# A recommendation tower with gathered embeddings: two pieces of pairs a tile, split tables' rests in PSUM, early hot rows on two engines, three field slots, a last tile in quarters

## The chip, the cores and the metric

The kernel runs on one core of one Trainium2 chip. The metric is the device time of one launch in microseconds: 411.83 us, the median of three runs (410.06 to 412.24).

## The reference, cut to what matters

The batch has 2048 samples and 32 categorical fields. Each field has its own table with 16 columns: 1000 rows (six fields), 1250 rows (five), 12500 rows (ten) or 125000 rows (eleven).

```
e = jnp.stack([tbl_0[ids[:, 0]], ..., tbl_31[ids[:, 31]]], axis=1)   # 2048 x 32 x 16
z = jnp.sum(e[:, row, :] * e[:, col, :], axis=2)     # all 496 pairs row < col
h = jnp.concatenate([z, dense_ctx], axis=1)          # 2048 x 512, 16 dense columns
h = jnp.maximum(h @ W_top1 + b_top1, 0.0)            # 512 -> 512
h = jnp.maximum(h @ W_top2 + b_top2, 0.0)            # 512 -> 256
y = h @ W_top3                                       # 256 -> 1
```

Everything is float32.

## The kernel before, in words

The batch is cut into 16 tiles of 128 samples, one sample a partition; two tiles are a half (HALF = 256 samples, eight halves). The fields are reordered by table size, and fetched in two ways.

**Looked up.** 15 fields (all of 1000 rows, all of 1250, and four of 12500; the three "kinds", of which the last, LAST, has 10 blocks a field) come from tables held in SBUF. A one-hot matrix ("hot") is made for each half from the row numbers ("wide", a row of numbers sent to all partitions by a DMA), and TensorE multiplies it with the table (`look_up`, L571, 186 matmuls a tile) into PSUM (rows_ps, one bank for each of four groups). A float32 table is first split into three bfloat16 parts: ScalarE casts the high part (`parts ... 0`, L363), VectorE subtracts it (the rest, L449), ScalarE casts the middle part (L357), VectorE subtracts that (the low part, L458). In `select` VectorE multiplies the looked-up rows with a mask (picked, L479) and sums over the positions (L488) into emb. Hot rows of half 0 are made on VectorE (`first_one_hots`, L467, one instruction a block); of half 1 the two small kinds too, while LAST's ten blocks are made on ScalarE in two steps (distance, L285, and one_hot, L293), as all later halves are. ScalarE goes through a list of such steps, STEPS, of which each iteration of its main loop runs one half.

**Gathered.** The other 17 fields are fetched by indirect DMAs that GpSimd issues, one a field and tile (L273), into one of SLOTS = 4 slots of emb. GpSimd waits for a slot until the multiplications of the tile four before it are done.

**Pairs.** When a tile's gathers have landed and its selections are done, ScalarE copies the fields into PSUM (emb_ps, L311) and extends emb to a ring of 48 fields (L312): `spread`. VectorE then makes the 496 pair products as circular distances 1 to 16 between the PSUM copy and the shifted ring: PIECES = 4 pieces of four distances (L509, L514 for half of distance 16), each into one of three prod buffers, each followed later by a sum over 16 columns into z (L524). VectorE's order for a tile is: `select` of the next tile, then four multiplications with the four sums woven in (L509, L509, L524, L509, L524, L509, L514, L524, L524).

**Tower.** In iteration t TensorE transposes the sums of tile t - 1 (`transpose`, L586), looks up tile t + 2, and runs for a half, in even iterations the first layer (L642) and in odd ones the second layer (L653) and the output (L664). ScalarE's iteration t is, in its own order: copy the transposed sums (zT, L320), three hot steps, `spread(t + 1)`, more hot steps, and in even iterations the four relus of the first layer (L333) among them, in odd ones the relus of the second layer (L341). The first layer's matmuls for m = 2 and 3 wait for the relus of m = 0 and 1, since they share two PSUM banks. SyncE loads the row numbers of half h (`load_wide`) and the dense columns; the load for half h + 1 stands behind the dense loads of half h, which wait for transposes.

**Last tile.** Its pieces 0 and 2 are not summed on VectorE but on TensorE: `summed` (L582) adds 16 strided planes of prod by 16 matmuls with the identity. The three prod buffers are all in use, so piece 3's multiplication waits until TensorE has finished piece 0. TensorE's order there is: second layer and output of the half of tiles 12 and 13, first layer of tile 14, `summed` piece 0, second layer and output of tile 14, then pieces 1, 2 and 3 each followed by its part of the first layer (L624), and the second layer and output of tile 15.

## Time and profile before

| | before |
|---|---|
| median of three runs | 411.83 us (410.06 to 412.24) |
| the profiled execution: its own time | 412.14 us |
| its span in the trace | 410.3 us |
| VectorE busy | 354.8 us, 86% |
| TensorE busy, mean granted clock | 317.1 us, 77%; 0.892 of full |
| GpSimd busy | 271.9 us, 66% |
| ScalarE busy | 265.5 us, 65% |

1.84 us of the profiled execution's own time lie outside its span. Busy time is an instruction's own duration. GpSimd's 66% is low only because the 0.30 us between two of its gathers are not counted as busy. Rows of the trace are in us from the span's start; durations of neighbouring VectorE instructions overlap by about 0.1 us, so sums over several instructions are taken from start to start.

### The profile page before, as it was taken

The page shows a single profiled execution, that of the slowest core. Times are in us where ns is not written, and L with a number is a line of the kernel's source. Part 1 is how long each engine was busy: PE and PEld are TensorE (multiplying, and loading weights), DVE is VectorE, ACT ScalarE, POOL GpSimd, SP SyncE. Part 2 cuts the span into 40 slices and gives each one's busy share as a digit, 9 for nine tenths or more (in the row PEclk, how much of TensorE's full clock was granted, in tenths as well). Part 3 has the DMA queues.
Part 4 walks back from the last instruction along what each step waited for, and adds up shares of the span by engine and source line. Part 5 has one row for each costly group of instructions (what it writes and reads, how often), then busy time and mean ns, then how long its engine had stood idle before and what let it go on. Part 6 is the DMA issues. An engine that isn't in the chain of part 4 may idle for free.

```text
span 410.3 us, 8535 instructions
## 1 busy us (share of the span) xinstructions
PE 317.1 (77%) x3598; PEld 296.8 (72%) x3598; DVE 354.8 (86%) x312; ACT 265.5 (65%) x280; POOL 271.9 (66%) x276
## 2 busy tenths in 40 slices
PE   0229920991999699969996999697969996758996
PEld 0229920991989598959896989697968995546996
DVE  4798994089999999999999999999999999999040
ACT  2464809999699859986998699859993021121112
POOL 5789777777777777777777777777777777600000
PEclk9999975797799979997999799979996999575999
DMA  7877100110311030113011300130101100100000
GB/s 185 260 204 252 10 7 7 9 10 6 105 7 11 6 105 8 10 9 105 6 11 7 106 8 10 7 106 6 11 6 10 8 8 6 8 0 0 2 1 1
DMA packets 17519, 16.89 MB, mean 41 GB/s; under 512 B 9964, under 2 KB 15196, under 8 KB 17482
## 3 DMA queue, kind: packets, MB, share of 16 engines
q1 hardware_dynamic: 8499, 14.04, 11.2%
q0 software_dynamic: 8704, 2.25, 7.1%
q8 instruction: 28, 0.46, 0.5%
q10 hardware_dynamic: 279, 0.07, 0.1%
q14 instruction: 9, 0.07, 0.1%
HBM read 16.27 MB, written 0.07 MB: 40 GB/s over the span
## 4 chain that ended last, share of the span: by engine, by line
DVE 60%; issue 12%; POOL 11%; PE 11%; ACT 3%; DMA 1%; DVEq 0%; ACTq 0%
DVE prod L509 28%; DVE z L524 22%; POOL emb L273 11%; DVE emb L488 5%; DVE picked L479 5%; PE rows_ps L571 3%; PE mlp_ps L653 3%; PE emb_ps L582 2%; PE mlp_ps L582 2%; ACT hot L293 1%; DVE prod L514 1%; PE mlp_ps L642 1%; ACT hot L285 1%; PE rows_ps L624 1%; DMA emb<-table,ids_all 1%
## 5 line engine op out<-in xcount | busy, mean ns | idle before, releaser
L273 POOL DMA_INDIRECT emb<-table,ids_all x255 | 240.8, 944 | 77.7 <-issue 77.7
L571 PE MATMUL rows_ps<-parts,hot 125*128 125x160 bf16 (+2 forms) x2976 | 188.6, 232 | 46.0 <-ACT hot L293 19.0
L571 PEld LDWEIGHTS rows_ps<-parts,hot 125*128 125x128 bf16 x2976 | 186.4, 106 | 47.2 <-ACT hot L293 19.3
L509 DVE TENSOR_TENSOR prod<-emb_ps,emb 128x2048 f32<-128x2048 f32 x64 | 135.9, 2144 | 12.2 <-PE emb_ps L582 12.2
L524 DVE TENSOR_REDUCE z<-prod 128x128 f32<-128x2048 f32 (+1 forms) x62 | 135.4, 2204 | 0.0
L285 ACT ACTIVATE hot<-wide,const 125x1024 bf16<-125x1024 f16 (+2 forms) x94 | 111.5, 1222 | 19.5 <-DMA wide<-numbers_dram 19.5
L293 ACT ACTIVATE hot<-hot,const 125x2048 bf16<-125x2048 bf16 (+2 forms) x59 | 103.7, 1779 | 0.1
L642 PE MATMUL mlp_ps<-zT,w_sb 128*128 128x256 f32 (+1 forms) x256 | 60.0, 392 | 7.4 <-ACT h L333 6.8
L642 PEld LDWEIGHTS mlp_ps<-zT,w_sb 128*128 128x128 f32 x256 | 48.5, 203 | 16.7 <-ACT h L333 9.2
L479 DVE TENSOR_TENSOR picked<-rows_ps,mask 128x384 f32<-128x384 f32 (+1 forms) x64 | 29.4, 516 | 17.8 <-PE rows_ps L571 17.7
L273 POOL DMA_INDIRECT emb<-table,ids_first x17 | 30.8, 1813 | 7.2 <-issue 4.9
L653 PE MATMUL mlp_ps<-h,w_sb 128*128 128x256 f32 (+1 forms) x144 | 32.6, 384 | 1.3 <-ACT zT L320 0.8
L311 ACT COPY emb_ps<-emb 128x512 f32<-128x512 f32 x16 | 9.3, 584 | 32.8 <-DMA emb<-table,ids_all 27.8
L653 PEld LDWEIGHTS mlp_ps<-h,w_sb 128*128 128x128 f32 x144 | 26.6, 205 | 5.3 <-issue 1.1
L488 DVE TENSOR_REDUCE emb<-picked 128x96 f32<-128x384 f32 (+1 forms) x64 | 28.8, 510 | 0.0
L586 PE MATMUL mlp_ps<-ident,z 128*128 128x128 f32 x61 | 12.9, 347 | 18.3 <-issue 18.1
L333 ACT ACTIVATE h<-mlp_ps,b_sb 128x256 f32<-128x256 f32 (+1 forms) x32 | 14.3, 449 | 18.8 <-PE mlp_ps L642 18.8
L664 PEld LDWEIGHTS mlp_ps<-w_sb,h 128*128 128x128 f32 x64 | 10.0, 236 | 21.1 <-issue 17.7
L664 PE MATMUL mlp_ps<-w_sb,h 128*128 128x1 f32 x64 | 10.6, 284 | 18.1 <-ACT h L341 18.1
L586 PEld LDWEIGHTS mlp_ps<-ident,z 128*128 128x128 f32 x61 | 8.7, 178 | 21.1 <-issue 20.8
L341 ACT ACTIVATE h<-mlp_ps,b_sb 128x256 f32<-128x256 f32 (+1 forms) x18 | 7.5, 447 | 15.1 <-PE mlp_ps L653 15.1
L320 ACT COPY zT<-mlp_ps 128x512 f32<-128x512 f32 x15 | 8.6, 574 | 9.4 <-PE mlp_ps L586 9.4
(42 smaller groups left out, 101.2 us busy)
## 6 DMA issues: line engine op xcount, KB each, us to landing
wide<-numbers_dram SPq DMA_DIRECT2D x8, 960.0 KB
emb<-table,ids_all POOLq DMA_INDIRECT x255, 2.3
prod<-tables SPq DMA_DIRECT2D x3, 700.0 KB
w_sb<-w SPq DMA_DIRECT2D x1, 1024.0 KB, 5.3
zT<-tables SPq DMA_DIRECT2D x1, 700.0 KB
w_sb<-w SPq DMA_DIRECT2D x1, 512.0 KB, 6.3
w_sb<-tables SPq DMA_DIRECT2D x1, 350.0 KB
h<-tables SPq DMA_DIRECT2D x1, 336.0 KB
```

The costliest lines, as they stand in the source:

```text
L273: nc.gpsimd.indirect_dma_start(emb[:, s, f * D:(f + 1) * D], None, gathered_tables[f - LOOKED], bass.IndirectOffsetOnAxis(ap=at, axis=0)). ...
L285: nc.scalar.activation(hot_of(n, half % 2, a), wide_of(n, half % 2), ACT.Abs, bias=const[0:k.rows, k.number + a:k.number + a + 1]).then_in ...
L293: nc.scalar.activation(blocks, blocks, ACT.Relu, bias=const[0:k.rows, 0:1], scale=-1.0).then_inc(hot_made[n], lot.stop - lot.start)
L479: nc.vector.tensor_tensor(picked[g][:, :, :].rearrange("p (f d) a -> p f d a", d=D), rows_ps[g][:, 0:(end - f) * D * k.inner].rearrange("p ...
L488: nc.vector.reduce_sum(emb[:, s, (first + f) * D:(first + end) * D], picked[g][:, :, :], AX_X).then_inc(selected, 1)
L509: last = nc.vector.tensor_tensor(o[:, 0:count * F * D].rearrange("p (r x) -> p r x", r=count), here[:, :].unsqueeze(1).to_broadcast([P, co ...
L524: nc.vector.reduce_sum(z[:, s, piece * P:piece * P + count], prod[:, number % PROD_BUFFERS, 0:count * D].rearrange("p (q d) -> p q d", d=D ...
L571: last = nc.tensor.matmul(rows_ps[g][:, (f - first) * k.inner * D:(f - first + 1) * k.inner * D], hot[n][0:k.rows, half % 2, a, f * HALF + ...
L586: return nc.tensor.matmul(out_ps, z[:, tile % SLOTS, c * P:(c + 1) * P], ident[:, :], start=True, stop=True, is_transpose=True)
L642: last = nc.tensor.matmul(mlp_ps[m % 2][:, cols], w1_sb[:, c, m * P:(m + 1) * P], zT[:, tile // 2 % 2, c, cols], start=(c == 0), stop=(c = ...
L653: last = nc.tensor.matmul(mlp_ps[m % 2][:, cols], w2_sb[:, c, m * P:(m + 1) * P], h1[:, c, cols], start=(c == 0), stop=(c == K2 - 1))
L664: last = nc.tensor.matmul(y_ps[:, t:t + 1], h2[:, c, cols.start + t * P:cols.start + (t + 1) * P], w3_sb[:, c:c + 1], start=(c == 0), stop ...
```

## The change

1. `pairs`: two pieces of eight distances a tile in place of four of four; both multiplications come first, then both sums. The kernel has one prod of four quarters, no rotating buffers. The next tile's multiplication waits for the tile's sums.
2. emb has three slots in place of four; z has two in place of four, so a tile's sums wait for the transpose of two tiles before, and dense loads wait for it too. SyncE's order puts `load_wide(h)` before the dense loads of tiles 2h - 4 and 2h - 3.
3. The split of the tables goes by ten units (the two small kinds, and each of the four LAST tables in two halves) in place of six. The rest is written to PSUM (`split_ps`, the banks of emb_ps and mlp_ps in turn), and the low part is the PSUM rest minus the middle part. ScalarE makes a unit's middle part before it waits for the next table.
4. Hot rows: of half 0, LAST's blocks are made by VectorE for tile 0 first (ten instructions on half the columns, during the split) and for tile 1 behind the split. Of half 1, six of LAST's ten blocks are made by VectorE (EARLY_BLOCKS) before `select(0)`, four remain for ScalarE, all of them before `spread(1)`.
5. `select` works by kind: three masks and three sums in place of four and four; LAST's two banks are read by one instruction.
6. Last tile: four quarters in prod; only quarter 0 is summed on TensorE, quarters 1 to 3 on VectorE, and the multiplication of quarter 3 waits for nothing of TensorE.
7. TensorE's order at the end: second layer and output of tiles 12 and 13 in iteration 14, ahead of the transpose of tile 14; quarter 0 of the last tile before tile 14's first layer. ScalarE's order follows.

```diff
-SLOTS = 4
-PIECES = 4
-PROD_BUFFERS = 3
-PLAIN = ((0, False), (1, False), (2, False), (3, False))
-ALTERNATING = ((0, True), (1, False), (2, True), (3, False))
...
+SLOTS = 3
+SUM_SLOTS = 2
+PIECES = 2
+QUARTERS = 4
+EARLY_BLOCKS = 6
...
+    QUARTER = [list(range(4 * q + 1, min(4 * q + 5, F // 2))) for q in range(QUARTERS)]
+    PIECE = [QUARTER[0] + QUARTER[1], QUARTER[2] + QUARTER[3]]
...
+        rows_in, scaled_rows = z_flat[:, 0:HALF].bitcast(I32), z_flat[:, HALF:2 * HALF]
+        numbers = z_flat[:, 2 * HALF:2 * HALF + HALF // 2].bitcast(F16)
...
+        raw = [h1[:, :, :].rearrange("p m n -> p (m n)"), w2_sb[:, :, :].rearrange("p m n -> p (m n)"), prod_flat]
+        tables, units = [], []
         for n, k in enumerate(kinds):
-            lot = k.fields if k.outer * k.inner < P // 2 else 1
-            tables += [(n, slice(f * k.outer, (f + lot) * k.outer)) for f in range(0, k.fields, lot)]
+            field = k.outer * k.inner * D
+            lot = k.fields if n < LAST else 1
+            for f in range(0, k.fields, lot):
+                half = lot * field // (1 if n < LAST else 2)
+                units += [(len(tables), n, c, half // 2) for c in range(f * field, (f + lot) * field, half)]
+                tables.append((n, slice(f * field, (f + lot) * field)))
...
+        emb_ps = psum("emb_ps", [P, 2, F * D])
+        mlp_ps = psum("mlp_ps", [P, 2, 2 * HALF])
+        late_ps = psum("late_ps", [P, 2, 512])
+        rows_ps = [psum(f"rows_ps_{k.name}", [P, 512]) for k in kinds[:LAST]]
...
+        def split_ps(u):
+            n, width = units[u][1], units[u][3]
+            return (emb_ps, mlp_ps)[u % 2][0:kinds[n].rows, :, 0:width]
...
+            s = tile % SUM_SLOTS
+            if tile >= SUM_SLOTS:
+                sp.wait_ge(transposed, tile - SUM_SLOTS + 1)
...
-                for tile in (2 * half, 2 * half + 1):
-                    sp.wait_ge(transposed, tile - SLOTS + 1)
+                for tile in range(max(2 * half - 4, SUM_SLOTS), 2 * half - 2):
                     load_dense(sp, tile)
+            for tile in range(2 * HALVES - 4, LAST_TILE + 1):
+                load_dense(sp, tile)
...
+                act.wait_ge(dist_made[n], (k.outer * (half - 1) - EARLY_BLOCKS if n == LAST else k.outer * (half - 2))
+                            + lot.stop)
...
+            def middle(u):
+                act.wait_ge(rest_made, u + 1)
+                nc.scalar.copy(part_of(u, 1), split_ps(u)).then_inc(middle_made, 1)
             act.wait_ge(numbers_made, 1)
-            act.dma_start(numbers_dram, numbers[:, :]).then_inc(numbers_stored, 16)
-            for i, (n, lot) in enumerate(tables):
-                act.wait_ge(tables_loaded[i], 32)
-                nc.scalar.copy(parts[n][0:kinds[n].rows, lot, 0, :], raw_of(n, lot)).then_inc(high_made, 1)
-                if i:
-                    middle(i - 1)
-            middle(len(tables) - 1)
-            ONE = len([x for x in STEPS if x[1] == LAST])
-            hot_steps(1, 0, 2)
+            act.dma_start(numbers_dram, numbers).then_inc(numbers_stored, 16)
+            for u in range(len(units)):
+                if u and units[u][0] != units[u - 1][0]:
+                    middle(u - 1)
+                    high(u)
+                else:
+                    high(u)
+                    if u:
+                        middle(u - 1)
+            middle(len(units) - 1)
...
+            ONE = [i for i, (step, n, at) in enumerate(STEPS) if n == LAST and (
+                at if step == "distance" else at.start) >= EARLY_BLOCKS]
+            for i in ONE[0:2]:
+                hot_steps(1, i, i + 1)
             spread(0)
-            hot_steps(1, 2, 8)
+            for i in ONE[2:]:
+                hot_steps(1, i, i + 1)
             spread(1)
-            hot_steps(1, 8, ONE)
...
-                    layers_end(t // 2 - 1)
+                    copy_end_sums(0)
                     for m in range(K2):
                         first_relu(t // 2, m)
-                    copy_end_sums(0)
                     layers_end(t // 2)
...
+            def rest(u):
+                dve.wait_ge(high_made, u + 1)
+                if u >= 2:
+                    dve.wait_ge(low_made, u - 1)
+                nc.vector.tensor_tensor(split_ps(u), unit_of(raw[units[u][1]], u), part_of(u, 0),
+                                        ALU.subtract).then_inc(rest_made, 1)
+            def low(u):
+                dve.wait_ge(middle_made, u + 1)
+                nc.vector.tensor_tensor(part_of(u, 2), split_ps(u), part_of(u, 1), ALU.subtract).then_inc(low_made, 1)
             def split_tables():
+                for u in range(len(units)):
+                    rest(u)
+                    if u:
+                        low(u - 1)
+                    if u == KINDS - 1:
                         first_one_hots(0, range(LAST))
-                    if i == KINDS:
-                        first_one_hots(0, [LAST])
-                    if i:
-                        n, lot = tables[i - 1]
-                        dve.wait_ge(middle_made, i)
-                        nc.vector.tensor_tensor(parts[n][0:kinds[n].rows, lot, 2, :], raw_of(n, lot),
-                                                parts[n][0:kinds[n].rows, lot, 1, :],
-                                                ALU.subtract).then_inc(low_made, 1)
-            def first_one_hots(half, some):
+                    if u == KINDS + 1:
+                        first_tile_hots(0)
+                low(len(units) - 1)
+                first_tile_hots(1)
+            def first_tile_hots(tile):
+                k = kinds[LAST]
+                dve.wait_ge(wide_loaded[0], 16)
+                for a in range(k.outer):
+                    hot_rows, rows = [x.rearrange("p (f i n) -> p f i n", i=TILES, n=P)[:, :, tile, :]
+                                      for x in (hot_of(LAST, 0, a), wide_of(LAST, 0))]
+                    nc.vector.tensor_scalar(hot_rows, rows, const[0:k.rows, k.number + a:k.number + a + 1], 0.0,
+                                            ALU.add, ALU.is_equal).then_inc(hot_made[LAST] if tile else hot_first, 1)
...
+            def reduce(tile, first_quarter, quarters):
+                s, first = tile % SUM_SLOTS, first_quarter * P
+                end = min(first + quarters * P, PAIRS)
+                nc.vector.reduce_sum(
+                    z[:, s, first:end], prod_flat[:, first * D:end * D].rearrange("p (q d) -> p q d", d=D),
+                    AX_X).then_inc(reduced, 1)
             def pairs(tile):
                 dve.wait_ge(emb_ready, 2 * (tile + 1))
-                if tile >= SLOTS:
-                    dve.wait_ge(transposed, tile - SLOTS + 1)
-                multiply(tile, 0)
-                for at in range(1, PIECES):
-                    multiply(tile, at)
-                    reduce(tile, at - 1)
-                    if tile == 0 and at == 1:
-                        select(1)
-                reduce(tile, PIECES - 1)
+                if tile:
+                    dve.wait_ge(reduced, PIECES * tile)
+                for piece in range(PIECES):
+                    multiply(tile, PIECE[piece], 2 * piece)
+                if tile == 0:
+                    select(1)
+                if tile >= SUM_SLOTS:
+                    dve.wait_ge(transposed, tile - SUM_SLOTS + 1)
+                for piece in range(PIECES):
+                    dve.wait_ge(multiplied, PIECES * tile + piece + 1)
+                    reduce(tile, 2 * piece, 2)
+            def last_pairs():
+                tile, before = LAST_TILE, PIECES * LAST_TILE
+                dve.wait_ge(emb_ready, 2 * (tile + 1))
+                dve.wait_ge(reduced, before)
+                multiply(tile, QUARTER[0], 0)
+                multiply(tile, QUARTER[1], 1)
+                multiply(tile, QUARTER[2], 2)
+                dve.wait_ge(transposed, tile - SUM_SLOTS + 1)
+                dve.wait_ge(multiplied, before + 2)
+                reduce(tile, 1, 1)
+                multiply(tile, QUARTER[3], 3)
+                for q in (2, 3):
+                    dve.wait_ge(multiplied, before + q + 1)
+                    reduce(tile, q, 1)
...
+            first_one_hots(1, [LAST], EARLY_BLOCKS)
             select(0)
             first_one_hots(1, range(LAST))
-            for tile in range(LAST_TILE + 1):
-                if 0 < tile < LAST_TILE:
+            for tile in range(LAST_TILE):
+                if tile:
                     select(tile + 1)
                 pairs(tile)
+            last_pairs()
...
+                    if tile == 0 and n == LAST:
+                        pe.wait_ge(hot_first, k.outer)
+                    else:
+                        pe.wait_ge(hot_made[n], k.outer * (half + 1))
+                    pe.wait_ge(masked[n], tile)
...
+                    if t == LAST_TILE - 1:
+                        second_layer(t // 2 - 1, t)
+                        output(t // 2 - 1)
+                elif 3 <= t < LAST_TILE:
+                    second_layer(t // 2 - 1, t)
                     output(t // 2 - 1)
+            end_transpose(0)
             first_layer(len(TURNS) - 2)
-            end_transpose(0)
-            second_layer(len(TURNS) - 2)
+            second_layer(len(TURNS) - 2, LAST_TILE)
             output(len(TURNS) - 2)
-            for at in range(1, PIECES):
-                end_transpose(at)
-                end_first_layer(at - 1)
-            end_first_layer(PIECES - 1)
-            second_layer(len(TURNS) - 1)
+            end_first_layer(0)
+            for q in range(1, QUARTERS):
+                end_transpose(q)
+                end_first_layer(q)
...
```

## Rows read from the trace of the kernel before

**Rows 1.** The page, part 1: busy time of each engine, share, instructions.
```profile
PE 317.1 (77%) x3598; PEld 296.8 (72%) x3598; DVE 354.8 (86%) x312; ACT 265.5 (65%) x280; POOL 271.9 (66%) x276
```

**Rows 2.** Waits: engine, line, releaser: us in total, times, longest.
```profile
POOL emb L273 <- issue: 82.6, 271, 0.3
ACT emb_ps L311 <- DMA emb<-table,ids_all: 27.8, 4, 9.7
...
DVE picked L479 <- PE rows_ps L571: 17.7, 3, 12.8
...
DVE prod L509 <- PE emb_ps L582: 12.2, 1, 12.2
```

**Rows 3.** Timeline of GpSimd, tile 0: start, us, what, idle before.
```profile
2.79 1.08 POOL L273 DMA_INDIRECT emb<-table,ids_first  x1 [2.35 <-DMA ids_first<-ids]
...
14.87 2.25 POOL L273 DMA_INDIRECT emb<-table,ids_first  x1 [0.30 <-issue]
...
26.10 1.28 POOL L273 DMA_INDIRECT emb<-table,ids_first  x1 [0.30 <-issue]
27.68 10.81 POOL L273 DMA_INDIRECT emb<-table,ids_first  x1 [0.30 <-issue]
```

**Rows 4.** Line L273, tiles 1 to 15: ns min/median/max, first, last start.
```profile
L273 POOL DMA_INDIRECT emb<-table,ids_all x255: 940/944/1117, 38.8 to 356.1; - x128
```

**Rows 5.** Timeline of VectorE, the split of the tables and the first pairs.
```profile
23.21 4.04 DVE L467 TENSOR_SCALAR hot<-wide,const 125x1024 bf16<-125x1024 f16 x10
27.18 1.82 DVE L458 TENSOR_TENSOR parts<-prod,parts 125x1600 bf16<-125x1600 f32 x1
...
44.70 4.48 DVE L509 TENSOR_TENSOR prod<-emb_ps,emb 128x2048 f32<-128x2048 f32 x2
```

**Rows 6.** Timeline of VectorE, one tile in the middle.
```profile
287.46 1.82 DVE L479 TENSOR_TENSOR picked<-rows_ps,mask 128x384 f32<-128x384 f32 x4
...
290.92 4.48 DVE L509 TENSOR_TENSOR prod<-emb_ps,emb 128x2048 f32<-128x2048 f32 x2
...
308.01 1.82 DVE L479 TENSOR_TENSOR picked<-rows_ps,mask 128x384 f32<-128x384 f32 x4
```

**Rows 7.** Timeline of TensorE: tile 2's lookup of LAST, and tile 13's whole lookup.
```profile
72.29 10.90 PE L571 MATMUL rows_ps<-parts,hot 125*128 125x160 bf16 x120 [18.02 <-ACT hot L293]
...
290.16 10.59 PE L571 MATMUL rows_ps<-parts,hot 125*128 125x64 bf16 x186
```

**Rows 8.** Timeline of ScalarE: from a spread to its iteration's last hot rows.
```profile
295.29 0.59 ACT L311 COPY emb_ps<-emb 128x512 f32<-128x512 f32 x1
...
308.47 2.62 ACT L293 ACTIVATE hot<-hot,const 125x1280 bf16<-125x1280 bf16 x2
```

**Rows 9.** Timeline of ScalarE: the last spread and the relus behind it.
```profile
358.50 0.59 ACT L311 COPY emb_ps<-emb 128x512 f32<-128x512 f32 x1 [7.48 <-DMA emb<-table,ids_all]
...
359.33 0.83 ACT L333 ACTIVATE h<-mlp_ps,b_sb 128x256 f32<-128x256 f32 x2
```

**Rows 10.** Timeline of TensorE: the layers of tiles 12 and 13.
```profile
351.07 6.77 PE L642 MATMUL mlp_ps<-zT,w_sb 128*128 128x256 f32 x16 [0.68 <-ACT zT L320]
359.85 5.41 PE L642 MATMUL mlp_ps<-zT,w_sb 128*128 128x256 f32 x16 [2.01 <-ACT h L333]
...
371.72 6.67 PE L653 MATMUL mlp_ps<-h,w_sb 128*128 128x256 f32 x16 [0.77 <-ACT zT L320]
```

**Rows 11.** The chain that ended last, its end: start, us, what.
```profile
380.07 3.68 PE mlp_ps L642 x32
383.75 6.99 PE emb_ps L582 x32
390.74 1.80 PE mlp_ps L653 x16
...
393.82 0.89 PE rows_ps L624 x8
...
403.85 0.69 ACT h L333 x3
```

More of the change, by code:

```diff
@@ L84, in dlrm_tower @@
                 STEPS += [("distance", n, a) for a in range(lots[i + 1].start + 1, lots[i + 1].stop)]
-    def number_of(tile, at):
-        return PIECES * tile + at
-    def reduced_up_to(tile, at):
-        return sum(not on_pe for t in range(tile) for _, on_pe in PLANS[t]) + sum(
-            not on_pe for _, on_pe in PLANS[tile][:at + 1])
     with ExitStack() as ctx:
@@ L463, in first_one_hots @@
+            def first_one_hots(half, some, most=P):
                 dve.wait_ge(wide_loaded[half], 16)
@@ L465, in first_one_hots @@
                     k = kinds[n]
-                    for a in range(k.outer):
+                    for a in range(min(k.outer, most)):
                         nc.vector.tensor_scalar(hot_of(n, half, a), wide_of(n, half),
@@ L560, in look_up, with summed @@
                 half, i = tile // 2, tile % 2
[L561 to L565 removed]
+                for n, k in enumerate(kinds):
+                    if tile == 0 and n == LAST:
[3 more added lines that the diff above has]
+                    pe.wait_ge(masked[n], tile)
+                    width = k.inner * D
+                    for f in range(k.fields):
                         if tile == 0:
[L567 to L568 removed]
+                            last_unit = max(u for u, (_, m, c, _) in enumerate(units)
+                                            if m == n and c < (f + 1) * k.outer * width)
+                            pe.wait_ge(low_made, last_unit + 1)
                         for a in range(k.outer):
+                            c = (f * k.outer + a) * width
                             for part in range(3):
                                 last = nc.tensor.matmul(
[L572 removed]
+                                    rows_of(n, f),
                                     hot[n][0:k.rows, half % 2, a, f * HALF + i * P:f * HALF + (i + 1) * P],
[L574 removed]
+                                    parts[n][0:k.rows, part, c:c + width],
                                     start=(a == 0 and part == 0), stop=(a == k.outer - 1 and part == 2))
[L576 to L580 removed]
+                    last.then_inc(looked_up[n], 1)
+            def summed(out_ps, q):
+                planes = prod[:, q, :].rearrange("p (q d) -> p d q", d=D)
                 for d in range(D):
@@ L755 @@
             [np.asarray(inputs[f"tbl_{f}"]).reshape(k.rows, k.outer, k.inner, D).transpose(0, 1, 3, 2).reshape(
-                k.rows, k.outer, D * k.inner) for f in order[k.first:k.first + k.fields]], axis=1))
+                k.rows, -1) for f in order[k.first:k.first + k.fields]], axis=1))
         for k in kinds]
```

251 lines of the change are left out of this document (96 added, 155 removed).

## The prediction

> **What bounds the kernel now.** I read the busy shares first, then the waits, then the timelines of the start, of one middle tile and of the end. VectorE is busy 354.8 of 410.3 us [rows 1], so it looks like the bound. The waits say where it stands still: 17.7 us for looked-up rows, nearly all at tile 2, and 12.2 us for TensorE at the last tile [rows 2]. Beside it stands an engine whose share of 66% hides its state: GpSimd waited for nothing but its own issue, never over 0.3 us at a time [rows 2]. It issues 272 gathers back to back from the start to 356.1 us [rows 4]; with 0.944 us each and 0.30 between, a tile takes it 17 x 1.247 = 21.2 us. A VectorE tile takes 20.55 us: 3.46 of select (290.92 - 287.46) and 17.09 of pairs (308.01 - 290.92) [rows 6]. So GpSimd is the slower of the two. VectorE starts its tiles so late that the gathers keep ahead of it, but the lead shrinks: the last gathers are copied at 358.50, after ScalarE waited 7.48 us for them [rows 9]. A gain on VectorE alone will run into that.
>
> GpSimd's own loss is at the start. Tile 0's 17 gathers begin at 2.8 and ought to end at 2.8 + 21.2 = 24.0 [rows 3]; the last of them begins at 27.68 and takes 10.81 us, to 38.49 [rows 3]. It sits there exactly while VectorE runs six subtractions of the split with both inputs in SBUF, one behind the other from 27.18 on [rows 5]. Loss: 38.5 - 24.0 = 14.5 us, and it shifts every later gather. With one operand in PSUM (masks, pair products) VectorE does not disturb it: the 255 later gathers never take over 1.117 us [rows 4].
>
> **The change part by part.**
>
> *Split through PSUM.* The low subtraction now reads PSUM and SBUF; by rows 4 it leaves GpSimd alone. The rest still reads two SBUF operands (ten of them, at most 0.9 us each, half of a 1600-column one of 1.82 [rows 5]), but no two stand side by side. A gather that meets such an instruction waits until it ends: 2.25 us in place of 0.94 beside a 1600-column one [rows 3]. Ten rests of 0.9 us over about 21 us catch a gather's start with chance 0.43 for 0.45 us on average, 0.19 us each; 17 starts, 3.3 us. In a layout of both queues I get only 1.3, so I take 2.3. The one-hot rows are fast single-input instructions: a gather that runs beside ten of them in a row takes 1.28 in place of 0.94 [rows 3, 5], 0.34 more. The change has 34 of them in place of 18, some 12 us of VectorE, beside ten gathers: 10 x 0.2 (for half-length ones a smaller step) = 2.0. With 0.7 for the first microseconds, which stay, GpSimd loses 5.0 in place of 14.5. All gathers come 9.5 us earlier; bounds 4 (the ten one-hots and rests hold GpSimd as the six subtractions did) and 12.
>
> The Trainium skill, "SBUF — State Buffer", section "SBUF: two separate sides", speaks against this part: VectorE in a two-port mode, too, takes the port pair that it shares with GpSimd as an exclusive lock for the whole instruction, and one-hot rows are of that kind, which the change adds. Rows 3 and 5 agree in the mechanism and give the price, 0.34 us a gather; that a hold goes on through six instructions (10.81 us) is more than the section's per-instruction lock would give (a gather of under 3 us).
>
> *Start of VectorE.* First pairs were at 44.70 [rows 5]. Added before them: six blocks of half 1 at 0.40 (2.4, from 4.04 for ten), 20 half-size instructions for ten full ones (1.4), eight more split instructions at 0.07 (0.6) and drains, because each rest waits for the low just before it (0.5); a wait of 1.3 us for tile 0's lookup is covered by the added work. First pairs at 48. Then tile 0 (17 us) and two selects. The 12.8 us of waiting for tile 2's lookup goes: TensorE stood 18.02 us for ScalarE's hot rows, which stood behind the spread of tile 1 [rows 7], and only four blocks are left for ScalarE, about 8 us, done before that spread. Tile 1's pairs, at 85.4 before, come at 72.5.
>
> *Fewer instructions a tile.* Start-to-start cost over the column time is 0.06 us; six instructions fewer make 0.36, a tile takes 20.2 in place of 20.55. The order of work costs nothing; the waits it adds have select (3.4 us) or the second multiplication between them and what they wait for.
>
> *Three slots.* GpSimd waits for the multiplications of the tile three before. For tile 4 it is ready at about 92 us, and tile 1's multiplications end at 72.5 + 8.5 = 81: 11 us of slack, growing by 1 us a tile. Nothing. *z in two slots*: a tile's sums want a transpose that is over by some 15 us. Nothing. *Row numbers loaded earlier*: ends ScalarE's waits for them, off the path.
>
> *Which engine then sets the pace.* VectorE would begin the last tile at 72.5 + 14 x 20.2 - 3.4 = 352. The last gathers are copied at 358.5 - 9.5 = 349.0. ScalarE now stands at every spread and its hot rows follow it: the iteration's last hot rows end 311.0 - 295.3 = 15.7 us after the spread [rows 8], the lookup behind them (8.5 us of the 10.59 [rows 7]) and the rest of a select (2.4) make a tile's pairs start at least 26.6 us after the spread of the tile before, that is at 314 for tile 13; VectorE by its own pace is there at 315. No loss, but no slack.
>
> *The end.* What sets it is the last spread, since ScalarE's four relus of tiles 12 and 13 stand behind it, and VectorE needs to be at the last tile only by 363. After the spread at 349.0: the first relu ends 1.3 later [rows 9], and the matmuls of m = 2 start (359.85 - 358.50 = 1.35 [rows 10]); m = 2 and 3 take 6.77 at a clock that has fallen to 1.2 GHz for lack of work, as they did at 351.07, rather than 5.41 [rows 10]; 0.65 for the relu; second layer 3.7 at 2.4 GHz (half of 6.67 [rows 10], since TensorE has then been at work for 7 us), relu 0.65, output 1.0: 349.0 + 14.1 = 363.1. From there TensorE's chain: transpose 0.6, quarter 0 summed 6.99, tile 14's first layer 3.68, relu 0.45, second layer 1.80, relu 0.54, output 0.58, quarter 0's part of the first layer 0.89, three times (transpose 0.13, copy 0.43, first layer 0.89) = 4.35, and the last relus to the end 410.3 - 403.85 = 6.45: together 26.3, each of these matmuls as in the chain's end [rows 11]. The second `summed` of 7 us is gone, and VectorE's quarters are summed 15 us after 352, at 367, well before they are wanted. Span 363.1 + 26.3 = 389.4; plus 1.84 outside it = 391.2, against 412.14 of the profiled execution. The median of the three runs is 0.3 lower: 391.
>
> So of 21 us, 9.5 come from the gathers, and the rest from the end, where 51.8 us behind the last spread (410.3 - 358.5) become 40.4. The 13 us gained at tile 2 buy nothing by themselves: with tile 1 still at 85.4, the last tile would begin at 365 and cost 2 us.
>
> **Rivals.**
>
> *The gathers are not relieved.* If the rests hold GpSimd through the lows and one-hots between them, its loss stays near 14.5 us. For it: the 10.81 us is one hold across six instructions. Against it: the gather beside ten one-hots took 1.28. Then 391 + 5.5 to 9.5 = 396.5 to 400.5.
>
> *More than forecast.* GpSimd loses nothing but 2 us and the layers of tiles 12 and 13 run at the clock of 5.41: 391 - 3 - 1.4 = 386 to 387; the second layer at 2.4 GHz is in the sum already. If that layer stays at 1.2 GHz, 394.
>
> *TensorE becomes the bound, slower than before.* ScalarE's standing at the spreads opens gaps in TensorE's work, its clock falls to 1.2 GHz in more stretches, and its 33.5 us of work for two tiles (two lookups 21.2, layers and transposes 12.3) grow. It has 42.5 us (two gather tiles). It decides from 27% of the work at half clock, and is slower than before from 45.5 us for two tiles, 36%: seven pairs of tiles x 3 us = 21, 412 and more. Against it: the mean clock before is 0.89 with gaps of the same kind, and the lookups keep 10.59.
>
> *The change doesn't do what it says at the last tile*: if the PE chain waits for VectorE there, at most the 4 us between 367 and what TensorE has by then: within the range.
>
> **How the numbers follow.** Forecast (gathers 7 to 12 us earlier, end chain as summed) 0.66: 391, own range 386 to 395. Gathers not relieved or the end longer 0.20: 396 to 401. More gain 0.06: 384 to 386. TensorE bound or another loss of the whole gain 0.05; no change 0.03. Range 384.5 to 399.5. A difference under 0.5% is about what a measurement of this kernel can't tell from none. Faster 0.92, same 0.03, slower 0.05.
>
> **What would show it.** Gathers: the last gather of tile 0 ends near 28 in place of 38.5, and the last spread stands near 349, behind a wait for gathers. Start: no wait over 2 us for tile 2's lookup; tile 1's pairs at 72 to 74. Pace: VectorE tiles of 20.2 with idle time only late. End: 40 us between the last spread and the end, one block of `summed`, no wait of VectorE for TensorE. Wrong it would be if some gathers still take over 3 us at the start, if GpSimd shows waits for multiplications (three slots), or if VectorE waits for lookups in the middle.

## The result, and the profile after

| | before | changed |
|---|---|---|
| median | 410.94 us, 4 runs | 388.73 us, 4 runs (388.13 to 389.77) |
| the profiled execution: its own time, span | 412.14, 410.3 us | 388.25, 386.4 us |
| ratio | | 0.9465, 95% interval 0.9418 to 0.9513 |

Forecast were 391 us and a range of 384.5 to 399.5. The first rows of the changed kernel are those that answer to [rows 1, 2]: busy time by engine, and the waits (engine, line, releaser: us in total, times, longest).

```profile
PE 303.0 (78%) x3567; PEld 284.8 (74%) x3567; DVE 356.4 (92%) x245; ACT 255.1 (66%) x279; POOL 260.0 (67%) x276
...
POOL emb L274 <- issue: 82.6, 271, 0.3
ACT emb_ps L312 <- DMA emb<-table,ids_all: 38.8, 9, 13.6
...
PEld mlp_ps L676 <- ACT h L333: 12.3, 2, 9.9
```

VectorE's two long waits of before are not in the list any more. GpSimd still waits for nothing but its own issue, so three slots hold nothing up, and ScalarE waits longer for gathers than before, 13.6 us at one spread. The chain of work that ended last, in shares of the span, goes through VectorE in the kernel before and through the gathers in the changed one (first line before, second changed):

```profile
DVE 60%; issue 12%; POOL 11%; PE 11%; ACT 3%; DMA 1%; DVEq 0%; ACTq 0%
```

```profile
POOL 67%; issue 22%; PE 8%; ACT 1%; DMA 1%; POOLq 0%
```

The gathers' start, which answers to [rows 3, 4] (start, us, engine, line, what): the last gather of tile 0, the first of tile 1, and the two that took longest.

```profile
23.52 0.94 POOL L274 DMA_INDIRECT emb<-table,ids_first  x1 [0.30 <-issue]
24.77 0.94 POOL L274 DMA_INDIRECT emb<-table,ids_all  x1 [0.30 <-issue]
...
31.02 1.69 POOL L274 DMA_INDIRECT emb<-table,ids_all  x1 [0.31 <-issue]
...
35.65 1.69 POOL L274 DMA_INDIRECT emb<-table,ids_all  x1 [0.30 <-issue]
```

Tile 0's gathers end at 24.5 in place of 38.5. VectorE's start and the middle and the end of its work, which answer to [rows 5, 6]: two pieces make one group "x2" here, their sums another.

```profile
49.09 8.21 DVE L526 TENSOR_TENSOR prod<-emb_ps,emb 128x4096 f32<-128x4096 f32 x2
...
72.61 8.20 DVE L526 TENSOR_TENSOR prod<-emb_ps,emb 128x4096 f32<-128x4096 f32 x2
...
335.00 8.20 DVE L526 TENSOR_TENSOR prod<-emb_ps,emb 128x4096 f32<-128x4096 f32 x2
...
343.46 8.46 DVE L539 TENSOR_REDUCE z<-prod 128x256 f32<-128x4096 f32 x2
352.02 6.69 DVE L526 TENSOR_TENSOR prod<-emb_ps,emb 128x2048 f32<-128x2048 f32 x3
```

Tile 1's pairs begin at 72.61, tile 14's at 335.00: 262.4 us for 13 tiles, 20.18 each. The last tile begins at 352.02.

The end, which answers to [rows 9 to 11]: ScalarE's last spread and the relus behind it, then TensorE.

```profile
347.22 0.59 ACT L312 COPY emb_ps<-emb 128x512 f32<-128x512 f32 x1 [13.61 <-DMA emb<-table,ids_all]
347.74 0.40 ACT L313 COPY emb<-emb 128x256 f32<-128x256 f32 x1
348.05 0.83 ACT L333 ACTIVATE h<-mlp_ps,b_sb 128x256 f32<-128x256 f32 x2
```

```profile
348.57 5.18 PE L676 MATMUL mlp_ps<-zT,w_sb 128*128 128x256 f32 x16 [9.50 <-ACT h L333]
354.32 3.72 PE L687 MATMUL mlp_ps<-h,w_sb 128*128 128x256 f32 x16 [0.56 <-ACT h L333]
358.69 1.02 PE L698 MATMUL mlp_ps<-w_sb,h 128*128 128x1 f32 x8 [0.66 <-ACT h L341]
359.58 0.63 PE L624 MATMUL mlp_ps<-ident,z 128*128 128x128 f32 x4
360.05 7.12 PE L620 MATMUL emb_ps<-ident,prod 128*128 128x128 f32 x32
367.01 3.74 PE L676 MATMUL mlp_ps<-zT,w_sb 128*128 128x128 f32 x32
```

TensorE stands 9.50 us for a relu that ScalarE could have made, had it not stood at the spread. The spread is 11.3 us earlier than in [rows 9], and the end follows it by 386.4 - 347.2 = 39.2 us in place of 51.8.

### The profile page after: what moved, and what is told of

Its sections match the earlier page's. It is cut to its first block, busy times and chain, and to the rows that moved or that the text cites. A ratio compares the mean times of both kernels' runs of the same rounds, so it can differ in the third digit from the quotient of the medians.

```text
span 386.4 us, 8377 instructions
## 1 busy us (share of the span) xinstructions
PE 303.0 (78%) x3567; PEld 284.8 (74%) x3567; DVE 356.4 (92%) x245; ACT 255.1 (66%) x279; POOL 260.0 (67%) x276
## 4 chain that ended last, share of the span: by engine, by line
POOL 67%; issue 22%; PE 8%; ACT 1%; DMA 1%; POOLq 0%
POOL emb L274 67%; PE mlp_ps L676 2%; PE mlp_ps L687 2%; PE emb_ps L620 2%; DMA emb<-table,ids_all 1%; PE rows_ps L658 1%; ACT h L333 1%; PE mlp_ps L698 1%; DMA ids_first<-ids 0%; PE late_ps L658 0%; ACT h L341 0%; POOLq L75 0%; ACT zT L325 0%; PE mlp_ps L624 0%; ACT emb L313 0%
## 5 line engine op out<-in xcount | busy, mean ns | idle before, releaser
L609 PE MATMUL late_ps<-parts,hot 125*128 125x160 bf16 x1920 | 139.5, 236 | 7.9 <-DVE hot L484 4.5
L609 PEld LDWEIGHTS late_ps<-parts,hot 125*128 125x128 bf16 x1920 | 136.2, 99 | 8.8 <-DVE hot L484 4.7
L539 DVE TENSOR_REDUCE z<-prod 128x256 f32<-128x4096 f32 (+3 forms) x33 | 133.3, 4075 | 0.0
L526 DVE TENSOR_TENSOR prod<-emb_ps,emb 128x4096 f32<-128x4096 f32 (+3 forms) x34 | 131.4, 3902 | 0.1
L609 PE MATMUL rows_ps<-parts,hot 125*128 125x64 bf16 (+1 forms) x1056 | 49.6, 221 | 24.7 <-DVE hot L492 17.8
L609 PEld LDWEIGHTS rows_ps<-parts,hot 125*128 125x128 bf16 x1056 | 48.4, 115 | 26.1 <-DVE hot L492 17.8
L687 PEld LDWEIGHTS mlp_ps<-h,w_sb 128*128 128x128 f32 x144 | 24.5, 190 | 4.9 <-ACT h L333 2.4
L333 ACT ACTIVATE h<-mlp_ps,b_sb 128x256 f32<-128x256 f32 (+1 forms) x32 | 14.4, 453 | 20.6 <-PE mlp_ps L676 20.6
L515 DVE TENSOR_REDUCE emb<-picked 128x96 f32<-128x384 f32 (+2 forms) x48 | 27.7, 626 | 0.0
L274 POOL DMA_INDIRECT emb<-table,ids_first x17 | 16.9, 993 | 7.1 <-issue 4.9
L506 DVE TENSOR_TENSOR picked<-rows_ps,mask 128x384 f32<-128x384 f32 (+1 forms) x32 | 16.3, 545 | 0.0
```

The costliest lines, as they stand in the source:

```text
L274: nc.gpsimd.indirect_dma_start(emb[:, s, f * D:(f + 1) * D], None, gathered_tables[f - LOOKED], bass.IndirectOffsetOnAxis(ap=at, axis=0)). ...
L333: nc.scalar.activation(h1[:, m, cols], source, ACT.Relu, bias=b1_sb[:, m:m + 1]).then_inc(h1_relu, 1)
L515: nc.vector.reduce_sum(emb[:, s, k.first * D:(k.first + k.fields) * D], picked[n][:, :, :], AX_X).then_inc(selected, 1)
L526: last = nc.vector.tensor_tensor(o[:, 0:count * F * D].rearrange("p (r x) -> p r x", r=count), here.unsqueeze(1).to_broadcast([P, count, F ...
L539: nc.vector.reduce_sum(z[:, s, first:end], prod_flat[:, first * D:end * D].rearrange("p (q d) -> p q d", d=D), AX_X).then_inc(reduced, 1)
L609: last = nc.tensor.matmul(rows_of(n, f), hot[n][0:k.rows, half % 2, a, f * HALF + i * P:f * HALF + (i + 1) * P], parts[n][0:k.rows, part, ...
```

## The experiments

All times are medians, spans are of the profiled execution, and unless said otherwise "later" and "more" are against the changed kernel (388.73; span 386.4). Spans of one kernel differ by 1 to 4 us between executions, so the starts of instructions are compared first. The runs were made in four batches, and the kernel before had medians from 410.16 to 410.94 in them: a difference of under 0.8 us between kernels of different batches says nothing.

**What starts the end chain.** `relus_first`: iteration 14 of ScalarE alone.

```diff
+                if t == LAST_TILE - 1:
+                    for m in range(K2):
+                        first_relu(t // 2 - 1, m)
+                    layers_end(t // 2 - 1)
                 if 0 < t < LAST_TILE:
                     spread(t + 1)
...
+                elif t == LAST_TILE - 1:
+                    pass
...
-                    if t == LAST_TILE - 1:
-                        layers_end(t // 2 - 1)
```

> The changed kernel with ScalarE's order altered in iteration 14 alone: the relus of tiles 12 and 13, both layers, before the last spread in place of behind it. Theory (the end chain starts at the last spread because those relus stand behind it): TensorE finishes these layers while ScalarE would have waited for gathers, the chain now starts when VectorE begins the last tile at 352.0: quarter 0 is summed from 354.3 in place of 360.05, span 386.4 - 5.7 = 380.7, time 383. Rival (the end is set by VectorE's or TensorE's work of the last tile as such): no change, 388.7.

Measured 382.70 us (382.02 to 384.07), ratio to before 0.9337 (0.9296 to 0.9379), span 381.0. In its trace TensorE has done both layers before the spread, and then waits for VectorE:

```profile
347.60 1.02 PE L702 MATMUL mlp_ps<-w_sb,h 128*128 128x1 f32 x8 [0.66 <-ACT h L341]
352.15 1.11 PE L628 MATMUL mlp_ps<-ident,z 128*128 128x128 f32 x4 [3.52 <-DVE z L543]
354.54 7.24 PE L624 MATMUL emb_ps<-ident,prod 128*128 128x128 f32 x32 [1.28 <-DVE prod L530]
```

So the last spread did set the end, by what stood behind it, and moving seven small instructions of ScalarE (four relus, two relus and a copy) beats both kernels: 6.0 us less than the changed one.

**Whether VectorE's work counts.** The same multiplication of tile 2 done twice, in the changed kernel (`extra_vector`) and in the one above (`relus_first_extra_vector`).

```diff
+                if tile == 2:
+                    multiply(tile, PIECE[0], 0, repeated)
+                    dve.wait_ge(repeated, 1)
```

> The changed kernel with one multiplication of eight distances done twice at tile 2: 4.4 us more of VectorE in the middle. Theory (the end chain starts at the last spread; VectorE reaches the last tile at 352.0 and is wanted only at 359.6): the last tile begins near 356.4, span and time stay, within 0.3 us of 386.4 and 388.7. Rival (VectorE's 92% of the span means that its work sets the time): +4.4 us, 393.

> The same 4.4 us of VectorE added to the kernel whose relus of tiles 12 and 13 stand before the last spread. Theory: there the bound has moved to VectorE, so all of it shows: span 381.0 + 4.4 = 385.4, time 387. Rival (both were bound by something common): no change, 382.7.

Measured 388.86 (five runs) and 387.99. In the changed kernel the last tile begins at 356.07, 4.05 us later, and the time moves by 0.1: VectorE, busy for 92% of the span, has slack. How much, the rows of the changed kernel give: quarter 0 is multiplied by 352.02 + 6.69 / 3 = 354.3, and TensorE comes to it at 360.05, 5.8 us later. With the relus first, 5.3 us are added in the median (the two kernels' runs reach over 2 and 3 us, so this is 4.4 within their spread); in the profiled executions the last tile begins at 355.71 in place of 352.20 and the span is 384.6 in place of 381.0, 3.5 and 3.6 us. The bound had moved to VectorE, as expected.

**Two pieces a tile** (part 1), undone on the base where VectorE counts: `relus_first_four_pieces`.

```diff
-PIECES = 2
+PIECES = 4
-    PIECE = [QUARTER[0] + QUARTER[1], QUARTER[2] + QUARTER[3]]
+    PIECE = QUARTER
```

> The same base (relus before the last spread, where VectorE's pace counts) with four pieces a tile in place of two: two more multiplications and two more sums for each of 15 tiles, 60 instructions of 0.065 us start to start: VectorE reaches the last tile 3.9 us later than 352.2, span 381.0 + 3.9 = 384.9, time 386.6. Rival (fewer and longer instructions bring nothing, the sums' pipeline hides their start): no change.

Measured 386.70, 4.0 more than its base. Tile 1's pairs begin at 74.62 and the last tile at 357.53, 282.9 us for 14 tiles against 352.20 - 72.78 = 279.4: 0.25 us a tile for four instructions. (The other 1.6 us by which this execution is later were there before the first pairs, at 50.85 in place of 49.26.) The part is worth that where VectorE counts; in the changed kernel itself, where it was not tried, the slack of 5.8 us would hide it.

**Sharing half 1's hot rows** (part 4), undone on the same base: `relus_first_early0`.

```diff
-EARLY_BLOCKS = 6
+EARLY_BLOCKS = 0
-            first_one_hots(1, [LAST], EARLY_BLOCKS)
```

> The same base with the sharing of half 1's hot rows undone: all ten LAST blocks on ScalarE, all before the spread of tile 1. Theory (ScalarE stood at tile 1's spread for late gathers, and that made most of the wait at tile 2): VectorE starts 2.4 us earlier, ScalarE ends the hot rows at 63.6, tile 2's LAST lookup at 72, tile 1's pairs at 74.5 in place of 72.8: span 382.7, time 384.5. Rival (the sharing removed the wait of 12.8 us at tile 2): tile 1's pairs at 83 to 85, span 392.

Measured 386.19, 3.5 more than its base. VectorE's wait at tile 2:

```profile
74.02 0.82 DVE L510 TENSOR_TENSOR picked<-late_ps,mask 128x640 f32<-128x640 f32 x1 [6.40 <-PE late_ps L612]
76.42 8.21 DVE L530 TENSOR_TENSOR prod<-emb_ps,emb 128x4096 f32<-128x4096 f32 x2
```

Tile 1's pairs come at 76.42: 3.6 us later than the base, not 1.7 and not 10 to 12. ScalarE ended its hot rows at 63.2, as expected; the lookup behind them took longer than I had put in, 10.61 us from 63.38 on in place of the 8.46 it takes in the base, at a granted clock of 0.50 for its first 2.6 us. Of the 12.8 us, 6.4 come back as a wait and 3.6 as a delay: the rest had hung on the late gathers, as the next experiment shows from the other side (5.5 us left).

**The gathers, in the kernel before.** `psum_rests_alone` gives it part 3 alone.

```diff
+            def rest(u):
+                dve.wait_ge(high_made, u + 1)
+                if u >= 2:
+                    dve.wait_ge(low_made, u - 1)
+                nc.vector.tensor_tensor(split_ps(u), raw_unit(u), part_unit(u, 0), ALU.subtract)...
```

> The kernel before with one part of the change alone: rests of the split in PSUM, in ten units. Theory: the gathers come about 11 us earlier (last spread could be at 347.5 in place of 358.5). There the end hangs on VectorE reaching the last tile, at 369.7, which gains only through ScalarE: its spread of tile 1 no longer waits until 61.3 for gathers, so the hot rows behind it and with them tile 2's lookup come some 8 us earlier; tile 1's pairs near 77 in place of 85.4, last tile near 361, span near 402, time near 403.5. Rival (the waiting at tile 2 is ScalarE's load of hot rows itself, and only sharing them with VectorE removes it): tile 1's pairs stay near 85, time 411 to 412.

Measured 405.44 (404.27 to 405.58), ratio 0.9889 (0.9852 to 0.9926), span 402.5. The last spread stands at 348.42, 10.1 us earlier than in [rows 9]; tile 1's pairs begin at 78.00 in place of 85.4, with 5.5 us of VectorE's wait left in place of 12.8; the last tile begins at 362.28 and the end follows 40.2 us behind it, as it did before (410.3 - 369.7 = 40.6). The theory holds in each step: 10.1 us of the gathers are worth 4.7 us of time here, since they reach the end only through tile 2's wait and VectorE.

`before_drains` leaves that kernel as it is but for pauses: each subtraction also waits for the one just before it.

```diff
                         dve.wait_ge(high_made, i + 1)
+                        if i >= 2:
+                            dve.wait_ge(low_made, i - 1)
...
                         dve.wait_ge(middle_made, i)
+                        dve.wait_ge(rest_made, min(i + 1, len(tables)))
+                        if i == len(tables):
+                            dve.wait_ge(low_made, i - 1)
```

> The kernel before with nothing altered but pauses: each subtraction of the split also waits for the one just before it. Six tables, 1600-column instructions, all in SBUF. Theory D: GpSimd gets in at each pause, no gather takes over 2.9 us, the last of tile 0 ends at 31 to 34 in place of 38.5; through ScalarE's spread of tile 1 (61.3 before) tile 1's pairs come 3 to 5 us earlier than 85.4, time 406 to 408.5 against 410.5. Rival S (long instructions are the cause): with GpSimd waiting up to 1.8 us at each, little less than before is lost; the long gather is cut into several of 2.7 us, last of tile 0 at 35 or later, time 409 to 411. Rival M (the 10.8 us are the memory traffic of weights and tables, over 380 GB/s in the same stretch): the gather of 10.8 us stays as it is.

Measured 405.45 (405.09 to 406.60), ratio 0.9860 (0.9830 to 0.9890): 5.2 us for three lines of waits, more than theory D gave. Its VectorE and its GpSimd in the stretch of the 10.81 us:

```profile
29.76 1.82 DVE L451 TENSOR_TENSOR prod<-prod,parts 125x1600 f32<-125x1600 f32 x1
31.68 1.82 DVE L463 TENSOR_TENSOR parts<-prod,parts 125x1600 bf16<-125x1600 f32 x1
33.61 1.83 DVE L451 TENSOR_TENSOR zT<-zT,parts 125x1600 f32<-125x1600 f32 x1
```

```profile
30.77 1.62 POOL L273 DMA_INDIRECT emb<-table,ids_all  x1 [0.30 <-issue]
32.70 1.63 POOL L273 DMA_INDIRECT emb<-table,ids_all  x1 [0.30 <-issue]
34.63 1.62 POOL L273 DMA_INDIRECT emb<-table,ids_all  x1 [0.30 <-issue]
```

The subtractions start 1.93 apart in place of 1.73, and one gather gets in at each pause: 30.77 + 1.62 - 0.94 = 31.45, just ahead of 31.68. No gather takes over 2.13. Rival M (memory traffic) falls with it: the DMA rate from 32 to 38 us is 352 GB/s here and 364 in the kernel before.

**The gathers, in the changed kernel.** `rest_sbuf` keeps the rests in SBUF, `rest_sbuf_no_wait` also leaves out the wait of each rest for the low before it, and `whole_units_sbuf` also joins the two units of a table to one of 1600 columns. The edits stand in this order, in part: the instructions that read the rests read them from SBUF too.

```diff
-                nc.vector.tensor_tensor(split_ps(u), unit_of(raw[units[u][1]], u), part_of(u, 0),
+                nc.vector.tensor_tensor(unit_of(raw[units[u][1]], u), unit_of(raw[units[u][1]], u), part_of(u, 0),
...
-                if u >= 2:
-                    dve.wait_ge(low_made, u - 1)
...
-                half = lot * field // (1 if n < LAST else 2)
+                half = lot * field
```

> The changed kernel with one part undone: the rests of the split are kept in SBUF (in place over the raw table), so both subtractions of each unit read two SBUF operands again. Theory (the gathers, through the last spread, set the time): GpSimd is held through neighbouring subtractions again; it gets in only where VectorE pauses for ScalarE. The last gather of tile 0 ends 3 to 5 us later than 24.5, tile 1's some 6 to 9 us later in all; the last spread moves from 347.2 to 353-356 and the span from 386.4 to 393-396 (time near 396). Rival (VectorE's pace sets the end, the gathers are a side matter): its instructions cost the same, so span and time stay at 386.4 and 388.7.

> The changed kernel with the rests kept in SBUF and, besides, without the wait of each rest for the low just before it (it guards only the shared PSUM banks), so neighbouring subtractions of up to 0.9 us each follow without a pause. Theory D (GpSimd gets in only where VectorE pauses, and that wait is the pause): gathers are held through whole runs of four or more subtractions; one takes 3 to 6 us in the stretch from 28 to 38 us, the last spread comes at 352 to 355 in place of 349.3. Rival S (it gets in at any instruction's end, and the short instructions of the ten units are what helps): no gather over 2 us, last spread at 349 to 350, time within 1 us of 390.9.

> The changed kernel with rests in SBUF, no wait between subtractions, and each LAST table subtracted as one unit of 1600 columns in place of two of 800. Theory L (GpSimd is held through a run when its instructions are long; the 800-column ones let it in at every end): one gather takes over 4 us in the stretch from 27 to 37 us, last spread at 352 to 356. Rival P (the strided table parts of the kernel before made the hold, not the length): no gather over 2.7 us, last spread at 348 to 351.

Measured 390.90, 391.32 and 392.00 (four, two and two runs). By the start of the last of all gathers, which shows what GpSimd lost over the whole run, and by the longest gather behind the first 10 us:

| kernel | last gather starts | longest | time |
|---|---|---|---|
| before | 356.09 | 10.81 | 410.94 |
| before, pauses | 350.31 | 2.13 | 405.45 |
| before, rests in PSUM | 346.01 | 2.07 | 405.44 |
| changed | 344.20 | 1.69 | 388.73 |
| changed, rests in SBUF | 346.96 | 1.71 | 390.90 |
| the same without the pause | 346.40 | 1.70 | 391.32 |
| the same, 1600-column units | 348.57 | 2.27 | 392.00 |

Undoing the PSUM part alone costs 2.8 us of the gathers and 2.2 of the time, about a third of what I expected (tile 0's last gather ends 0.7 us later, not 3 to 5); theory D falls in the changed kernel, and so does theory L (length), which gave over 4 us for one gather. In the last kernel two 1600-column subtractions stand one behind the other without a pause, and GpSimd gets in at the first one's end (34.55 + 1.90 - 0.94 = 35.51):

```profile
33.81 1.81 DVE L456 TENSOR_TENSOR prod<-prod,parts 125x1600 f32<-125x1600 f32 x1
35.55 3.55 DVE L461 TENSOR_TENSOR parts<-prod,parts 125x1600 bf16<-125x1600 f32 x2
```

```profile
34.55 1.90 POOL L274 DMA_INDIRECT emb<-table,ids_all  x1 [0.31 <-issue]
36.75 1.43 POOL L274 DMA_INDIRECT emb<-table,ids_all  x1 [0.30 <-issue]
```

One difference between this and the kernel before, where six such instructions kept it out for 9.9 us, is the layout of the split tables: there the three parts of a block lie side by side, so every operand in them jumps after 160 columns; the changed kernel has each part in one piece. The length of the run is another: six instructions of 1.8 us without a pause there, at most three here and at most five of 0.9 us in `rest_sbuf_no_wait`. Neither was tried by itself. And a gather was held over several instructions in a second kernel too, beside one-hot rows of 0.48 us each that have no part in this layout, in `psum_rests_alone` (start, us; then ns min/median/max, first and last start):

```profile
24.70 2.07 POOL L295 DMA_INDIRECT emb<-table,ids_first  x1 [0.30 <-issue]
```

```profile
L500 DVE TENSOR_SCALAR hot<-wide,const x10: 477/482/484, 22.6 to 26.2; 125x1024 bf16<-125x1024 f16 x10
```

That is 1.13 us over the usual 0.94, longer than any one of them. So the cause of the long hold stays open: it needs instructions without a pause, and something besides, and neither the length of the instructions nor their SBUF operands alone.

**Quarter 2 of the last tile on TensorE** (part 6 undone): `quarter2_pe`.

```diff
-                for q in (2, 3):
+                for q in (3,):
...
-                if q == 0:
+                if q in (0, 2):
```

> The changed kernel with one part undone: quarter 2 of the last tile is summed on TensorE (16 strided planes) as before and not on VectorE. Theory (TensorE's chain is the end; VectorE's sums are done 10 us before they are wanted): the 7.0 us of the second block of sums come back in full less the transpose that it replaces: +6.8 us, span 393.2, time 395.5. Rival (part of it hides in the gaps where TensorE waits for ScalarE's copies, 0.35 each): +5.5 to 6.

Measured 395.57 us, span 393.1: 6.8 us more in time, 6.7 in span. The whole block of strided sums, less the transpose in its place, is on the chain.

**TensorE's order for tile 14** (part 7, its second half, undone) on the base with relus first: `relus_layer_first`.

```diff
-            end_transpose(0)
             first_layer(len(TURNS) - 2)
+            end_transpose(0)
             second_layer(len(TURNS) - 2, LAST_TILE)
...
```

> The kernel with the relus of tiles 12 and 13 before the last spread, and besides TensorE's old order for tile 14: its first layer ahead of quarter 0's sums. Theory: there TensorE stands idle from the transpose (352.2) until quarter 0 is multiplied (354.5); the first layer, 3.7 us, fits partly into that gap once its copy is done (353.9), quarter 0's sums begin at 357.6 and end at 364.6, the relu before the second layer hides behind them: 1.2 us gained, span 379.8, time 381.5. Rival (the order is worth nothing since both are on the chain): 381.0 and 382.7.

Measured 383.11 (five runs, 382.08 to 385.51) against 382.70: nothing gained, where 1.2 us were expected. Its trace, of the slowest of the five executions, shows a reason:

```profile
353.44 1.11 PE L628 MATMUL mlp_ps<-ident,z 128*128 128x128 f32 x4 [4.50 <-DVE z L543]
355.23 6.48 PE L680 MATMUL mlp_ps<-zT,w_sb 128*128 128x128 f32 x32 [0.68 <-ACT zT L321]
```

The layer took 6.48 us where it takes 3.74 behind the sums: after 4.5 us without work TensorE was granted 1.2 GHz (0.50 of full from 355.2 to 358.2, 1.00 from 361.6). In `relus_first` the sums stand in that place, and they do not pay: 7.24 us from 354.54 on, at a granted clock of 0.50 until 358 and 0.96 from then on, against 7.15 at 1.00 in the kernel before. So the order of the base puts the block that loses nothing at 1.2 GHz where the clock is low. What the gap gave, the clock took from the layer; how much it took in the other four executions no trace shows.

## Why the prediction was right, point by point

*What bounds.* Right for the changed kernel: gathers, not VectorE, set its pace. The last tile 4.05 us later cost 0.1 us, and the chain of work has 67% on GpSimd. In the kernel before the chain has 60% on VectorE and 11% on GpSimd, and 10.1 us of the gathers alone gave 4.7 us there. So the account that 9.5 us come from the gathers and the 13 us of tile 2 "buy nothing by themselves" is too simple: the gain needs both. Were tile 1's pairs at 85.4 again, VectorE would be 12.8 us later against 5.8 of slack, which is 7.0 us by an estimate from these rows; the prediction said 2. Its 363 is when TensorE is free, but the first quarter's multiplication (2.2 us) must be over by then, and TensorE was free 3.5 us earlier than summed.

*Size of the gathers' gain.* 11.3 us against 9.5. The mis-sized term is what GpSimd still loses at the start, 5.0 in my sum and 14.5 - 11.3 = 3.2 in the trace: tile 0's last gather ended at 24.5, not near 28 (24.0 + 5.0 would even be 29), and the longest holds, 1.69 us twice, fell into tile 1. My layout of both queues had given 1.3 us for the rests; I took 2.3, towards the mean, and with 1.3 the sum is 4.0.

*Its cause.* Half right, and this is the step that the totals hide. The forecast put the gain down to the rests in PSUM. Alone in the kernel before that part gives it nearly all (10.1 of 11.3 us); taken out of the changed kernel it costs 2.8 us. Two things came together, either of which ends the long hold: PSUM, and something else of the change (layout, shorter runs of subtractions, or another) that lets GpSimd in between two of them. By the Trainium skill, "SBUF — State Buffer", section "SBUF: two separate sides", the lock is held for one instruction; the three SBUF kernels agree (a gather waits at most until the running instruction ends, 1.71 and 2.27 us), the kernel before does not (10.81 us), nor does `psum_rests_alone` (2.07 beside instructions of 0.48).

*VectorE's start.* Forecast 48 and 72.5 for the first two tiles' pairs; measured 49.09 and 72.61 (of the 1.1 us, 0.7 are the 20 half-size one-hot instructions: 6.1 us, put in at 5.4). The reason given for the second was wrong in its weights: I had the sharing of hot rows remove the 12.8 us. With rests in PSUM alone 7.4 us of tile 1's delay are gone already, and the sharing taken away costs 3.6.

*Pace.* 20.18 a tile against 20.2; the last tile at 352.02 against 352. Three slots and two of z cost nothing: GpSimd shows no wait for multiplications. The bound through ScalarE's hot rows, 314 for tile 13, comes to 295.3 - 9.5 + 26.6 = 312.4 by its own terms; nothing hung on it. The rival of a slower TensorE did not come either: its mean granted clock is 0.915 against 0.892 before.

*The end.* 39.2 us behind the last spread against 40.4. The term that was mis-sized is the layer of m = 2 and 3: 5.18 in place of 6.77, the difference being when the clock rises: mean granted 0.71 over these 5.18 us, 0.55 over the 6.77 of the kernel before. In other executions of the same work it was 5.48, 5.63, 6.12 and 6.78, so 1.6 us of this stretch are not to be forecast. The second layer at 2.4 GHz took 3.72 as the sum has it, though half of the 6.67 that it was said to come from is 3.3. The three small steps of the last quarters take 1.62 each in place of 1.45 (0.63 from the transpose to the layer's matmuls in place of 0.56, 0.99 for these in place of 0.89), and the sum's end was 0.5 short for it.

*Sum.* 386.4 = 389.4 - 1.8 (gathers) - 1.2 (end). Both errors went the same way and are each under 2 us. The rival of a larger gain was summed at 386 to 387 and given its chance for 384 to 386; the measured 388.7 lies in neither.

## What to carry to other kernels

An engine that shows only 67% busy can be the bound if it waits for nothing: look for its waits, not its share, and follow what an in-order engine has queued behind the wait for it. Here the best step was neither in the gathers nor in VectorE's 92%, but seven ScalarE instructions moved ahead of one wait. And when a part is credited with a gain, take it out of the finished kernel as well as adding it to the old one: 10 us one way and 2.8 the other mean that something else in the change does the same.

## What the runs showed of the hardware that was not expected

A gather that GpSimd issues while VectorE subtracts from SBUF to SBUF waits, in the three SBUF kernels, until that instruction ends, and then gets in even where the next follows without a pause (34.55 + 1.90). In one kernel it did not get in for 9.9 us and six instructions [rows 3, 5], and a wait that set their starts 1.93 in place of 1.73 us apart was enough to let it in each time. Beside one-hot rows of 0.48 us one gather was held for 1.13 us, over more than one instruction. TensorE's layer of 32 matmuls took 6.48 us behind 4.5 us of idleness, at a granted clock of 0.50 and then 0.62, and 3.74 at 1.00 behind the sums; the block of 32 matmuls that adds strided planes took 7.24 us behind such a gap in `relus_first`, at 0.50 and then 0.96, and 7.15 at 1.00 in the kernel before.
